# A conditioned two-layer block in f32: the order of the modulation products, of their loads and of the statistics at the kernel's start

**Profile.** The page is one execution under the profiler, slowest core; times in us unless marked ns, Lnnn a source line. Parts: engine busy times, 40 slices in busy tenths (PEclk is TensorE's granted clock), DMA queues, the critical chain, the costliest instruction groups (busy, mean ns, idle before and its releaser), DMA issues.

```text
span 90.5 us, 1748 instructions
## 1 busy us (share of the span) xinstructions
PE 86.5 (96%) x576; PEld 75.8 (84%) x576; DVE 59.7 (66%) x164; ACT 63.8 (70%) x143; POOL 64.7 (72%) x77
## 2 busy tenths in 40 slices
PE   5999999999999999999989999999999999999980
PEld 3769896788879889979877998988989888999970
DVE  1479994994996892994795679944623765533730
ACT  2765768998996999947999997977408999500000
POOL 5056967096989899769999949999998029992300
PEclk9999589999999999999999999999999999999999
DMA  2999997018999960000000000019374003003351
GB/s 45 323 373 398 396 341 246 1 36 257 342 391 413 422 246 7 0 0 4 0 0 0 0 7 0 0 64 253 53 279 163 7 0 116 0 0 116 117 172 59
DMA packets 6967, 12.78 MB, mean 141 GB/s; under 512 B 880, under 2 KB 2464, under 8 KB 6960
## 3 DMA queue, kind: packets, MB, share of 16 engines
q1 hardware_dynamic: 6672, 12.41, 38.8%
q10 hardware_dynamic: 288, 0.28, 1.0%
HBM read 10.03 MB, written 2.65 MB: 140 GB/s over the span
## 4 chain that ended last, share of the span: by engine, by line
PE 69%; ACT 12%; DVE 6%; DMA 4%; issue 4%; POOL 2%; SPq 0%; ACTq 0%; POOLq 0%
PE ps_up L799 9%; PE ps_up L800 8%; PE ps_down L838 8%; PE ps_up L804 8%; PE ps_down L840 8%; PE ps_down L839 8%; PE ps_tr L787 5%; DMA xres<-in_x_dram 4%; ACT xhat L360 4%; ACT norm_hi L373 4%; ACT ps_up L383 3%; DVE stats L476 2%; PE ps_up L812 2%; PE ps_up L829 2%; DVE norm_lo L496 2%
## 5 line engine op out<-in xcount | busy, mean ns | idle before, releaser
L838 PE MATMUL ps_down<-w_down_hi,h_hi 128*128 128x256 f32 x80 | 23.2, 290 | 0.0
L839 PE MATMUL ps_down<-w_down_lo,h_hi 128*128 128x256 f32 x80 | 22.6, 283 | 0.0
L840 PE MATMUL ps_down<-w_down_hi,h_lo 128*128 128x256 f32 x80 | 22.6, 283 | 0.0
L722 POOL TENSOR_TENSOR xres<-xres,branch 128x512 f32<-128x512 f32 x14 | 18.0, 1295 | 6.2 <-DVE branch L522 6.1
L715 POOL TENSOR_TENSOR xres<-xres,gate 128x512 f32<-128x512 f32 x16 | 20.6, 1308 | 0.0
L512 DVE TENSOR_TENSOR h_lo<-ps_up,h_hi 128x512 fp32r<-128x512 f32 x24 | 15.5, 683 | 7.5 <-ACT h_hi L390 7.5
L383 ACT ACTIVATE ps_up<-ps_up,up_bias 128x256 f32<-128x256 f32 x48 | 19.1, 474 | 1.1 <-PE ps_up L804 1.1
L799 PE MATMUL ps_up<-norm_hi,w_up_lo 128*128 128x512 f32 x44 | 17.9, 406 | 0.3 <-ACT norm_hi L373 0.3
L800 PE MATMUL ps_up<-norm_hi,w_up_hi 128*128 128x512 f32 x44 | 17.3, 393 | 0.0
L360 ACT ACTIVATE xhat<-xres,mean_rstd,rstd 128x256 f32<-128x256 f32 x28 | 14.8, 627 | 3.0 <-POOL mean_rstd L700 2.9
L476 DVE BATCH_NORM_STATS2 stats<-xres 128x6 f32<-128x256 f32 x32 | 11.7, 415 | 6.6 <-POOL xres L722 3.8
(11 more groups left out here) (82 smaller groups left out, 115.7 us busy)
## 6 DMA issues: line engine op xcount, KB each, us to landing
gate<-gate_scratch SPq DMA_DIRECT2D x7, 512.0 KB, 8.0
xres<-in_x_dram SPq DMA_DIRECT2D x8, 256.0 KB, 5.3
out_dram<-xres SPq DMA_DIRECT2D x6, 256.0 KB, 2.0
ada_sb<-in_ada_w_dram SPq DMA_DIRECT2D x5, 256.0 KB, 6.0
w_up<-in_ff_w_dram SPq DMA_DIRECT2D x1, 512.0 KB, 5.9
gate<-gate_scratch SPq DMA_DIRECT2D x2, 256.0 KB, 3.6
w_down<-in_ff_w_dram SPq DMA_DIRECT2D x1, 512.0 KB, 5.8
xhat_scratch<-squares SPq DMA_DIRECT2D x4, 128.0 KB, 2.4
```

The lines of the kernel that those rows point to most:

```text
L722: pool.tensor_tensor(dst, dst, branch[:, i % 2, hb, :, :], ALU.add).then_inc(residual_done, 1)
L838: pe.matmul(dst, tile_cols(i, t, h_hi[:, i % 2, m, :]), w_hi[:, m, :], start=(m == 0), stop=False)
L839: pe.matmul(dst, tile_cols(i, t, h_hi[:, i % 2, m, :]), w_lo[:, m, :], start=False, stop=False)
L840: mm = pe.matmul(dst, tile_cols(i, t, h_lo[:, i % 2, m, :]), w_hi[:, m, :], start=False, stop=(m == M[n] - 1))
```

**Old kernel.**

| | before |
| --- | --- |
| time, median of 2 (us) | 94.35 (94.18 to 94.52) |
| the profiled execution: own time / span (us) | 92.63 / 90.5 |
| TensorE matmul busy | 86.5 us, 96% |
| GpSimd busy | 64.7 us, 72% |
| ScalarE busy | 63.8 us, 70% |
| VectorE busy | 59.7 us, 66% |
| chain that ended last, by engine | PE 69%, ACT 12%, DVE 6%, DMA 4%, issue 4%, POOL 2% |
| DMA | 12.78 MB, mean 141 GB/s |

**Task.**

```python
# x: (8, 256, 256), t: (8, 256), all float32
emb = silu(t) @ ada_w + ada_b
shift_msa, scale_msa, gate_msa, shift_mlp, scale_mlp, gate_mlp = split(emb, 6, axis=-1)
norm = ln(x) * (1.0 + scale_msa[:, None]) + shift_msa[:, None]
h = gelu(norm @ ssm_w1 + ssm_b1)                   # 256 -> 256
x = x + gate_msa[:, None] * (h @ ssm_w2 + ssm_b2)
norm2 = ln(x) * (1.0 + scale_mlp[:, None]) + shift_mlp[:, None]
hf = gelu_tanh(norm2 @ ff_w1 + ff_b1)              # 256 -> 512
x = x + gate_mlp[:, None] * (hf @ ff_w2 + ff_b2)   # 512 -> 256
```

**Patch.** The first layer's SCALE weights go from ScalarE's queue to the sync queue, behind the first x. The up weights go behind the SHIFT weights. The four modulation weights and the row biases go ahead of the third group's x. On TensorE the SHIFT modulation and the shift product come ahead of the second transposes of run 0, and `modulation_rows` goes between the hi and the lo products of run 0; five warming matmuls go. On VectorE `up_bias_of(0)` and the two row operations come earlier, the two halves of run 2's statistics later, and the cast of the second layer's up weights goes behind `split_h(0, ...)`. On GpSimd the low part of those weights goes from ahead of `ln_scales(3)` to behind `ln_scales(4)`.

```diff
@@ sync queue
             load_x(0)
+            load_ada(0, SCALE)
             load_x(1)
+            load_ada(0, SHIFT)
             load_w(w_up[0], w1, w_up_loaded[0])
-            load_ada(0, SHIFT)
             load_x(2)
             load_x(3)
             load_w(w_down[0], w2, w_down_loaded[0])
-            load_x(4)
-            load_x(5)
             for n, part in SIDE_BY_SIDE:
                 load_ada(n, part)
             load_row_biases()
+            load_x(4)
+            load_x(5)
             load_w(w_up[1], ff_w1, w_up_loaded[1])
@@ ScalarE
             act.dma_start(columns_sb[:, :], columns).then_inc(columns_loaded, 16)
-            act.dma_start(ada_sb[:, 0, SCALE], ada_w[:, 0, SCALE]).then_inc(ada_loaded[0][SCALE], 16)
@@ VectorE
             scale_of(0)
+            shift_of(0)
             normalise(0, 1)
             ln_stats(1, first_half)
-            shift_of(0)
             ln_stats(1, second_half)
+            up_bias_of(0)
             split_norm(0, 0)
             split_norm(0, 1)
-            ln_stats(2, whole)
-            up_bias_of(0)
+            rows_of_modulations()
+            bias_rows()
+            ln_stats(2, first_half)
             split_norm(1, 0)
             split_norm(1, 1)
-            rows_of_modulations()
-            bias_rows()
+            ln_stats(2, second_half)
+            split_h(0, 0)
+            split_h(0, 1)
             dve.wait_ge(w_up_loaded[1], 16)
             dve.tensor_copy(w_up_hi[1][:, :, :], w_up[1][:, :, :]).then_inc(w_up_hi_ready[1], 1)
-            split_h(0, 0)
-            split_h(0, 1)
@@ GpSimd
             ln_scales(2)
-            split_weight(w_up_lo[1], w_up[1], w_up_hi[1], w_up_hi_ready[1], w_up_lo_ready[1])
+            add_bias(0)
             ln_scales(3)
-            add_bias(0)
             add_branch(0, 0)
             add_branch(0, 1)
             add_bias(1, [0])
             ln_scales(4)
+            split_weight(w_up_lo[1], w_up[1], w_up_hi[1], w_up_hi_ready[1], w_up_lo_ready[1])
             add_bias(1, [1])
@@ TensorE
-            keep_warm(20)
+            keep_warm(16)
             pe.wait_ge(silu_ready, 1)
             modulation(SCALE, ps_scale0, scale_summed)
+            modulation(SHIFT, ps_shift0, shift_summed)
             pe.wait_ge(ident_ready, 1)
-            keep_warm(1)
             transpose_xhat(0, 0)
-            modulation(SHIFT, ps_shift0, shift_summed)
+            pe.wait_ge(w_up_loaded[0], 16)
+            pe.wait_ge(scale_ready, 1)
+            shift_product()
             transpose_xhat(0, 1)
             pe.wait_ge(w_up_hi_ready[0], 1)
             first_up_hi(0)
             first_up_hi(1)
             first_up_rest()
+            modulation_rows()
+            transpose_xhat(1, 0)
             first_up_lo(0)
+            transpose_xhat(1, 1)
             first_up_lo(1)
-            transpose_xhat(1, 0)
-            pe.wait_ge(scale_ready, 1)
-            shift_product()
-            transpose_xhat(1, 1)
-            pe.wait_ge(shift_ready, 1)
-            modulation_rows()
```

**Predicted.** TensorE hardly idles from 6.6 us and is fed just in time by ScalarE, VectorE and GpSimd in the first layer. 94.35 + 0.8 + 0.7 us and a little for later SHIFT weights gave 96.0 us, range 94.2 to 97.5.

**Outcome.** New time over old: 1.061, so slower.

The changed kernel took 98.26 us (median of 11, 97.36 to 99.82) beside 93.12 us (median of 10, 91.69 to 94.52) of the kernel before: ratio 1.061, 95% interval 1.055 to 1.067, so clearly slower. The two profiled executions have spans of 90.5 and 95.9 us; the 5.4 us between them are what has to be found.

A forecast was written before the change was run, and what follows sets the result against it.

The forecast's parts named there:

- two of three causes: Late scales of run 2, 0.8 us lost, and late scales of run 5, 0.7 us lost.
- the third: Start of the first layer: SHIFT modulation fills TensorE's wait for the first normalised tile, 0 to 0.5 us gained.
- the base: Time of the kernel before, 94.35 us, to which the losses were added.
- The statistics of run 2: VectorE: second half behind norm_lo of run 1 puts the scales at 19.5 us, 1.5 us late, leaving 0.8 us.
- slack ahead of norm_hi and of the up products: Run 2: about 0.7 us of slack taken off the 1.5 us delay.
- The weights' low part: GpSimd: 2.40 us of w_up_lo behind run 4's scales make run 5's scales 1.4 us late, leaving 0.7 us.
- TensorE's stored products: Ahead of run 5: products of run 4 and down products of run 3 hide half of the 1.4 us.
- The start: First layer: the 0.96 us SHIFT modulation moves into TensorE's wait, 0 to 0.5 us gained.
- SHIFT weights that land late: Start of the first layer: probably give back part of the SHIFT modulation's gain; a little added to the sum.
- The gates: Gates arriving earlier gain nothing, as no instruction waits for them on the chain.

The follow-up runs named there:

- run 0: A numbered part of the kernel's own work, not a follow-up; its hi and lo products have the modulation rows moved between them in the changed kernel.
- run 2: A numbered part of the kernel's own work, not a follow-up; ScalarE normalised it at 17.96 us before, and its scales ended at 22.41 us changed.
- run 5: A numbered part of the kernel's own work, not a follow-up; its first up products started at 47.30 us before, 52.72 us changed.
- run 1: A numbered part of the kernel's own work, not a follow-up; its first up products started at 15.74 us before, 18.21 us changed.
- run 3: A numbered part of the kernel's own work, not a follow-up; the changed kernel puts add_bias(0) ahead of its scales on GpSimd.
- run 4: A numbered part of the kernel's own work, not a follow-up; the changed kernel puts the 2.40 us of w_up_lo behind its scales on GpSimd.

**Why the prediction was wrong.**

The prediction was 96.0 us, from 94.2 to 97.5; measured were 98.26 us. It had the direction and two of three causes; it sized both too small and had the third with the wrong sign. It also started from 94.35 us, the median of two executions that were both long ones; over ten the kernel before took 93.12 us. So it forecast a rise of 1.65 us where 5.1 us were measured, and the base hid 1.2 us of the error.

**The main cause.** The change made three things late that TensorE waits for: the first products (later loads, the SHIFT modulation ahead of the transposes, and a longer stretch at TensorE's lower level), the scales of run 2, and the scales of run 5. Between the profiled executions (90.5 and 95.9 us) they cost 2.5, 1.5 and 1.4 us. The two later ones, 2.9 us together, are shown by undoing each alone: with run 2's statistics whole and early again, run 2's first up product came 1.75 us sooner after run 1's; with the low part of the second layer's up weights back at its old place on GpSimd, run 5's came 1.43 us sooner after run 2's. Put alone into the kernel before, the two moves made these stretches 1.81 and 2.56 us longer. They don't simply add in the whole time: with both undone and the new start kept, the spans were 94.2 to 95.0 us, no shorter than with either one undone (93.9 to 94.7 and 94.0 to 94.9 us), as run 1 started at 19.67 us and not near 18.4 us.

**The statistics of run 2: right mechanism, the term mis-sized.** The prediction had the scales at 19.5 us, 1.5 us too late for ScalarE, and took off 0.7 us for slack ahead of norm_hi and of the up products, leaving 0.8 us. Measured were 1.5 us. In the changed kernel ScalarE stood idle for 1.91 us before normalising run 2 and TensorE for 0.99 us before the up products. Counted from run 1's first up product, which itself came 2.47 us late, the normalising came 2.08 us later than before (22.51 against 17.96 us) and not 1.5 us: the scales were ready at 22.41 us, so 0.4 us later than the prediction's sum, and ScalarE took them up 0.1 us after that. Of the 0.7 us of slack 0.54 us was there; most of it is the 0.40 us that ScalarE had waited for TensorE's transposes ahead of norm_hi in the kernel before and no longer waits. So the delay was the term too small by 0.6 us, and the slack too large by 0.2 us.

**The weights' low part: right mechanism, the term mis-sized.** The prediction had 1.4 us of delay at the scales of run 5 and let TensorE's stored products hide half. The 1.4 us were right to 0.01 us (from run 2 to run 5 25.10 against 23.69 us), and none were hidden. TensorE's stored products only moved its idle time: the eight transposes of run 5's normalised tiles took 0.8 us longer and started 0.2 us later, and at run 5's first up product it waited 0.72 us for norm_hi, beside 0.28 us before. In the kernel before the chain from 28.8 to 47.2 us already went through ScalarE, VectorE and GpSimd and never through TensorE, so nothing there can be late for free. With the low part put back alone, 1.43 us of the stretch came back, so the term was half of what it should have been.

**The start: this step failed.** The prediction counted 0 to 0.5 us gained, as the SHIFT modulation (0.96 us) would fit into TensorE's wait for the first tile, and allowed only a little for SHIFT weights that land late. The first up product of run 1 came 2.47 us later. The runs show two things in its place.

First, the new loads and the new order cost 0.9 us even at a like clock: with the five warming matmuls put back, and a profiled execution whose granted clock falls in the same slices as in the kernel before, run 1 started at 16.64 us against 15.74 us. The second x now comes behind the SCALE weights on one queue, and VectorE, which takes its statistics before it normalises the first tile, began them at 6.00 us there and at 5.61 us in the changed kernel, instead of 5.02 us. The new order of the first loads alone, in the kernel before, gave a ratio of 1.011 (1.006 to 1.016), with TensorE idle 1.07 us until the first tile. And the SHIFT modulation, now ahead of the transposes, waits for its own weights: 0.37 us with the warming back, 0.98 us with both later moves undone, and 1.53 us in each kernel where one later move was undone.

Second, TensorE's level. The prediction priced matmuls by their durations in the kernel before and had no term for the five warming matmuls that go. In the changed kernel, eight small modulation matmuls took about 1.9 us and not 1.0 us, and all went at the lower level until about 13.5 us. Taking these five warming matmuls alone from the kernel before made it slower by a ratio of 1.024 (1.016 to 1.032), with run 1's first up product at 17.66 us, 1.92 us late, and all four spans at 92.0 to 92.5 us. The Trainium skill states in "TensorE: Matmul & The Clock Gate", Part 1, that the array runs at 1.2 or 2.4 GHz after how busy it has lately been, and that the same kernel varies from run to run in where it changes. The modulation matmuls here (0.12 and 0.23 us each) agree with two levels a factor of two apart, and the level did rise at different times: about 13.5 us in the changed kernel's profile, about 17 us in that of the changed kernel with the warming, the statistics and the weights' low part back.

**What stays open.** The warming matmuls are not all of it. With them back, two of four executions of the changed kernel still had a span 3 us longer than the other two; with eight more between the modulations it was again two of four, and 3.5 us or more. And the five needn't be there for the upper level: in the two kernels where one later move was undone, with sixteen warming matmuls, the SCALE modulation took 1.03 us; TensorE then waited 1.53 us for the SHIFT weights and was at the lower level soon after, and run 1 came at 18.41 and 18.46 us all the same. The warming matmuls themselves differ: all start at 1.04 us, but sixteen took 3.26 to 3.60 us and twenty 3.68 to 4.45 us. What decides the level in a given execution wasn't found, and so it isn't shown how much of the changed kernel's late start is due to the five that went. The split of the 2.5 us into 0.9 us of order and 1.6 us of clock holds for the profiled executions, not for each. The pieces moved on VectorE (the cast of the second layer's up weights, the row operations, the up bias) weren't undone one by one; with the statistics and the weights' low part both back, the stretch from run 2 to run 5 stayed 0.3 to 0.6 us longer than before.

**The gates.** The prediction said that nothing waits for gates that come earlier. That holds for the kernel before, where add_bias(0) ran at 22.99 us without a wait. But the change moves add_bias(0) ahead of the scales of run 3. In the kernel before with only the two later moves, add_bias(0) waited 4.13 us for the gates, to 26.31 us, and held those scales. In the changed kernel it didn't wait, though with little to spare: with run 2's statistics early again it waited 4.48 us, to 22.12 us, and in the changed kernel it started at 22.36 us.

**What to carry to other kernels.**

When an idle gap of a slow engine is to be filled, ask whether the piece that moves there has its data at that time, and what stands behind it in the list; here its weights came so late (waits of up to 1.53 us) that it reached past the gap. A move of 1 to 2 us on a helper engine is free only where its next consumer still waits for somebody else; where the chain passes through helpers, a delay that they cannot hide is a delay of the kernel, and "TensorE has work in store" should be counted as nothing until its wait at the next meeting is read. Compare several executions by stretch, between places that every variant passes, before giving a difference to an edit: here the stretches behind the start repeated to 0.3 us where the lists were the same, while the start moved by up to 3 us.

**What the runs showed of the hardware.**

A granted clock that reads 1.00 is no proof of the upper level: between 4.8 and 13.5 us it read 1.00 in the changed kernel, while eight hi products of 256 columns took 2.13 us; in another of these kernels the same eight took 2.14 us with the row at 0.50:

```profile
11.81 2.14 PE L813 MATMUL ps_up<-norm_hi,w_up_hi 128*128 128x256 f32 x8
```

```profile
PEclk9995559999999999999999999999999999999999
```

Both rows are of the changed kernel with the weights' low part back. The durations of equal shapes tell the level, the row only its recorded falls.

The same GpSimd power of 128 by 4 values took 1.04 us in the kernel before, 1.29 us in the changed kernel and 1.77 us with the two later moves alone, each time for the scales of run 2. What VectorE did beside it differs among the three; that this is the reason wasn't tested.
